# The order of two entries in SyncE's queue: the key swap and the back weights of a transformer kernel

### What is the reference?

```python
for l in range(L):                                    # L = 6
    x = attention(x, None,    ..., causal=True) + x   # self-attention, 128 keys
    x = attention(x, context, ..., causal=False) + x  # cross-attention, 2048 keys
    x = feedforward(x, ...) + x

def attention(...):
    q = (xn @ wq).reshape(b, n, 16, 64) ...
    k, v = split(kv @ wkv)                            # one key head, 64 wide
    k, v = concat(null_kv, k), concat(null_kv, v)
    sim = einsum('bhid,bjd->bhij', l2norm(q) * 4, l2norm(k) * 4)
    out = einsum('bhij,bjd->bhid', softmax(sim), v)
    return layernorm(out @ wo, out_g)
```

### Which lines change?

In the loop over layers 1 to 5, `swap(l * B + 1, 1)` stands two entries earlier: ahead of the wait for `ff_w2` and of the two DMAs of `back_weights(l)`.

```diff
@@ -389,9 +389,9 @@
                 context(l * B + 1)
                 swap(l * B, 0)
                 context(l * B + 2)
+                swap(l * B + 1, 1)
                 sp.wait_ge(sem("ff_w2"), l * B)
                 back_weights(l)
-                swap(l * B + 1, 1)
                 context(l * B + 3)
                 swap(l * B + 2, 0)
             swap(RUNS - 1, 1)
```

### What did one profiled run look like?

One profiled execution on the slowest core, in us unless ns is written; L12 is line 12 of the kernel. 1 busy time (PEld: TensorE's weight loads), 2 busy tenths in 40 slices (PEclk: granted clock), 3 DMA queues, 4 the chain that ended last, 5 costly groups with the idle time before them and its releaser, 6 DMA issues.

```text
span 2808.6 us, 44144 instructions
## 1 busy us (share of the span) xinstructions
PE 2519.6 (90%) x12652; PEld 1529.2 (54%) x12652; DVE 2314.1 (82%) x4427; ACT 2057.7 (73%) x3861; POOL 613.8 (22%) x392
## 2 busy tenths in 40 slices
PE   4799999989999998999998999998999999999776
PEld 2455555555555555555555555555555555555455
DVE  6688889888888887888887887887888887888876
ACT  2677877777877877778777877877787787788541
POOL 2312312312212213123123123122132131230000
PEclk7899999999999999999999999999999999999986
DMA  3000010000000001001001001001001001000000
GB/s 120 23 8 16 24 34 16 23 29 16 23 31 20 24 1 44 9 16 49 9 16 44 8 16 49 8 16 44 4 21 39 12 23 29 16 9 24 1 1 4
DMA packets 16661, 64.43 MB, mean 23 GB/s; under 512 B 2241, under 2 KB 7410, under 8 KB 11642
## 3 DMA queue, kind: packets, MB, share of 16 engines
q1 hardware_dynamic: 16378, 61.13, 6.8%
HBM read 48.25 MB, written 0.29 MB: 17 GB/s over the span
## 4 chain that ended last, share of the span: by engine, by line
DVE 32%; PE 28%; issue 21%; POOL 10%; ACT 7%; DMA 2%; DVEq 1%; SPq 0%; ACTq 0%; POOLq 0%
DVE PL L634 11%; POOL rn L420 7%; PE psS L1050 6%; PE psO L1098 4%; PE psO L1101 4%; PE psO L1099 4%; DVE rows_sb L613 3%; ACT P L888 3%; DVE rows_sb L605 3%; DVE oTs L618 2%; ACT PH L885 2%; DVE ss L568 2%; PE psL L1155 2%; POOL qs_all L461 2%; PE psL L1162 2%
## 5 line engine op out<-in xcount | busy, mean ns | idle before, releaser
L634 DVE TENSOR_TENSOR PL<-P,PH 128x512 fp32r<-128x512 f32 x1536 | 1126.4, 761 | 121.9 <-ACT P L888 67.9
L885 ACT ACTIVATE PH<-psS 128x512 fp32r<-128x512 f32 x1536 | 955.4, 622 | 155.7 <-PE psS L1050 134.2
L888 ACT ACTIVATE P<-psS 128x512 f32<-128x512 f32 x1536 | 964.2, 628 | 72.8 <-DVE PL L634 72.6
L1050 PE MATMUL psS<-QT,KT 128*128 128x512 f16 x3072 | 926.1, 385 | 0.8 <-ACT P L888 0.7
L1098 PE MATMUL psO<-PH,V 128*128 128x512 f32 x1536 | 880.7, 573 | 0.0
L1101 PE MATMUL psO<-PL,V 128*128 128x512 f32 x1536 | 608.3, 396 | 0.0
L1099 PE MATMUL psO<-PH,VL 128*64 128x512 f32 x1536 | 607.1, 395 | 0.0
L1050 PEld LDWEIGHTS psS<-QT,KT 128*128 128x128 f16 x3072 | 215.1, 99 | 339.5 <-issue 247.0
L1098 PEld LDWEIGHTS psO<-PH,V 128*128 128x128 f32 x1536 | 293.5, 191 | 181.3 <-issue 8.8
L1101 PEld LDWEIGHTS psO<-PL,V 128*128 128x128 f32 x1536 | 289.7, 189 | 154.1 <-issue 2.6
L420 POOL TENSOR_TENSOR rn<-ssc,neghalf 128x16 f32<-128x16 f32 (+2 forms) x73 | 235.6, 3228 | 354.2 <-DVE ssc L569 302.2
(11 more groups left out here) (365 smaller groups left out, 2844.2 us busy)
## 6 DMA issues: line engine op xcount, KB each, us to landing
ctx_sb<-ctxT SPq DMA_DIRECT2D x24, 1024.0 KB, 4.8
KT<-KT SPq DMA_DIRECT2D x48, 256.0 KB, 3.7
W<-wpack SPq DMA_DIRECT2D x6, 1280.0 KB, 6.3
W<-wpack SPq DMA_DIRECT2D x6, 1088.0 KB, 7.0
W<-wpack SPq DMA_DIRECT2D x6, 576.0 KB, 5.2
KT<-biasM SPq DMA_DIRECT2D x1, 1024.0 KB
W<-tail_w SPq DMA_DIRECT2D x1, 832.0 KB
P<-biasW SPq DMA_DIRECT2D x1, 512.0 KB
```

What stands on the lines that cost most here:

```text
L634: nc_v.tensor_tensor(PL[:, here, :], P[:, t % PSLOTS, :], PH[:, here, :], ALU.subtract).then_inc(sem("p_lo"), 1)
L885: nc_a.activation(PH[:, t % HSLOTS, :], bank, ACT.Exp, scale=SIM_SCALE).then_inc(sem("p_hi"), 1)
L888: nc_a.activation(P[:, t % PSLOTS, :], bank, ACT.Exp, scale=SIM_SCALE).then_inc(sem("ca_exp"), 1)
L1050: ins = mm(bank, keys[part], q, start=(part == 0), stop=(part == 1))
```

### How fast was the old version?

| what | value |
|---|---|
| time, median of 3 runs | 2809.85 us (2808.43 to 2814.73) |
| the profiled execution's own time | 2810.37 us |
| its span | 2808.6 us |
| mean granted TensorE clock | 0.971 |
| PE busy | 2519.6 us (90%) |
| DVE busy | 2314.1 us (82%) |
| ACT busy | 2057.7 us (73%) |
| POOL busy | 613.8 us (22%) |
| DMA, 64.43 MB, mean | 23 GB/s |
| swap DMA (KT<-KT, 256 KB, 48 of them), median from issue to landing | 3.7 us |
| back weights DMA (W<-wpack, 1280 KB, 6 of them), median from issue to landing | 6.3 us |
| granted clock, 600 to 625 / 630 to 632 / 632 to 634 / 636 to 638 us | 1.00 / 0.50 / 0.50 / 1.00 |

### What was predicted before the run?

The prediction took TensorE as the tightest engine, so late window starts are paid in full. Five stalled windows, 6.59 us for the first and 34.1 us together, off 2809.85 us gave 2776.0 us, range 2770 to 2785 us.

### What happened to the run time?

New time over old: 0.9915, so faster.

The changed kernel takes 2788.28 us (median of 4 runs, 2784.75 to 2789.28) against 2811.64 us before on the same chip: 0.9915 of the time, 95% interval 0.9898 to 0.9932. That is 23.4 us less. Forecast were 34 us less, and the measured time lies above the forecast range of 2770 to 2785 us. The profiled executions span 2787.6 and 2808.6 us.

A forecast was written before the change was run, and what follows sets the result against it.

The forecast's parts named there:

- the sign: Whole kernel: faster by over 0.2% with a chance of 0.95, within 0.2% with 0.04, slower with 0.01.
- the swap would leave right behind the turned keys: First of five window starts: swap leaves SyncE at about 614.4 us, lands at about 619 us; window begins at about 625 us.
- nothing would wait for the back weights: Back weights leave at 618.1 us as before and are first read some 14 steps into the next window.
- the misread cause: Five window starts: TensorE's standing of about 5 us each, 24.8 us in total, was put down to the late swap.
- the failed term: Window with the stall 113.28 us against 106.69 us for the plain one after it; over all five windows, 34.1 us saved.
- the right remainder: Milder form of the opposing outcome: some 2 us left at each of the five boundaries, giving 2786 us; no separate chance.
- The low clock after a stall of 5 us: After the idle stretch the granted clock is 0.50 of full speed from 630 to 634 us, and goes with the stall.

The follow-up runs named there:

- the swap between the wait and the weights: The kernel before, with the swap moved between SyncE's wait for the feed-forward and the back weights; 2803.37 us (0.9972).
- run 3: Not a follow-up: a cross-attention run inside the kernel, at whose start the loop over windows jumps back; query and front-part weights travel shortly before.
- run 21: Not a follow-up: a cross-attention run inside the kernel, at whose start the loop over windows jumps back; back weights travel shortly before.
- the weights out of the way: The changed kernel, with SyncE holding the back weights until the null scores of the next window are done; 2786.12 us (0.9903).

### Why was the prediction right about the sign and wrong about the size?

The main cause of the measured gain: five window starts, at which the loop over windows also jumps back, no longer have data in flight on the DMA engines while the jump is made. That jump and data together make the long wait is shown by the runs told below; that what waits is the fetch of the jump's instructions is read from the traces. TensorE's idle time at them fell from 24.8 us to 9.5 us in total, 15.4 us, and about 9 us more came from the stretch behind them, where the granted clock had been 0.50 and is now mostly 1.00. From even start to even start these five pairs of windows are together 24.7 us shorter; the profiled span is 21.0 us shorter and the median 23.4 us.

- The prediction said that the swap would leave right behind the turned keys, at about 614.4 us, and be there at about 619 us, well before the window starts, with the weights behind it. Right: it left 0.07 us behind the keys (616.53 us in this trace, where everything runs 2.1 us later), its last packet ended 3.5 us later, and TensorE was ready 7 us after that.
- It said that nothing would wait for the back weights. Right: with them held back until the next window had begun, over 9 us later, the kernel took 2786.1 us, no slower than the changed kernel's 2788.3 us.
- It took the standing of TensorE, 5 us five times, for the wait for the swap. Wrong, and this is the misread cause. With the swap early, but the weights sent across the jump, the waits were back at 4.65 to 5.08 us and the kernel took 2814.7 us, though the last packet of the swap had ended 11.7 to 12.1 us before the starts. With the same weights in flight and no jump at these starts the waits were 0.3 us (2799.4 us for the kernel, against 2798.2 us for the same loop with the weights not held). The late swap by itself, with the jump moved elsewhere, cost 2.3 to 2.8 us. In the kernel before, the swap was not the last to come: the matmul stood 3.1 to 3.5 us behind the last packet of the swap, against 0.8 to 1.0 us where it was; a 16 KB packet of instructions ended 2.2 us ahead of it. The late swap did its harm mostly as traffic: its packets were in flight until 1.4 to 1.8 us after TensorE was ready, those of the weights had ended before. The profile called the wait "issue", which names no releaser; the prediction supplied one.
- It valued a window without the stall at 106.69 us, the length of the plain window after it, and took 6.8 us in the mean off each of the five, 34 us in all. This is the failed term. A window that ends in the jump back is 108.0 to 108.5 us long with nothing else wrong (109.9 us in the fifth, where the clock fell again), so 9.5 us of the 34.1 us could not be had: the five distances between context loads went from 567.6 us to 543.0 us. The trace of before held the right comparison: at the five other odd starts, which jump without a late swap, TensorE waited 1.42 to 2.22 us, against 0.3 us at the even ones, and the windows that end there were 107.8 to 108.6 us long, 108.25 us in the mean. Valued against that, the change would have been put at 26 us.
- It named the right remainder for another reason: some 2 us left at each of the five starts, blamed on a late input, and 2786 us as the time. That this lies close to 2788.3 us is luck: no late input is left there. Holding the weights back left 1.38 to 2.04 us; moving the jump to the even starts took the odd starts to 0.3 us and put 2.4 to 3.0 us on nine even ones (2798.2 us). So the remainder is the jump.
- The low clock after a stall of 5 us and its end with the stall were forecast and seen: 0.50 between 630 and 634 us before, 1.00 at the same place of the changed kernel.

The Trainium skill, Runtime: NRT & Kernel Launch, section Instruction fetch mechanics, says that a taken branch whose target is outside the pages held forces a DMA fetch of the target before execution goes on. The traces agree: TensorE waited 1.4 to 3.0 us at the jumps with no large packets in flight when it was ready, 3.4 to 5.1 us at those with such packets, and 0.3 us at the same starts without a jump and without a late swap.

What stays open: that the 16 KB packet on queue 8 is the one TensorE waits for rests on its steady distance to the first matmul and on its absence at the starts within a pass; no run names its owner, and that the packet itself queues behind data is inferred from its time. With the swap between the wait and the weights the data ended about as long after TensorE was ready as before (1.2 to 1.4 us against 1.4 to 1.8 us), yet the waits were 3.4 to 3.9 us and not 4.8 to 5.1 us; that is not explained. Why a jump costs 1.9 us at odd and 2.6 us at even starts wasn't tried, but the traces show what goes with it: at the even jumps with waits of 2.39 to 3.00 us two packets of queue 8 lie in the 5.4 us ahead of the matmul, and at the three with 1.41 to 1.88 us, as at the odd ones, there is one. In the changed kernel's trace the windows behind the jumps at runs 3 and 21 were each 1.6 us longer, the clock having fallen there; why it falls after some such stops and not after others stays open too.

### What carries over to other kernels?

When a wait is put down to "issue", compare it with the same place in passes that have no such neighbour, and ask whether the loop jumps there: a stall with a late DMA beside it isn't shown to be that DMA's. Value a removed stall against a window that differs in that stall alone, here the other windows that end in a jump (107.8 to 108.6 us) and not the plain ones (106.7 us). Keep large transfers off the last microseconds ahead of a loop's jump back: 1.3 MB moved across it cost the whole gain of 23 us in a 2.8 ms kernel, while the same transfer across a start without a jump cost nothing.

### What did the runs show of the hardware that had not been expected?

- A jump back costs more while data passes. At the 15 jumps of the eight traces at which packets of 4 KB and more were in flight when TensorE was ready, they ended 1.2 to 2.2 us later and it waited 3.43 to 5.08 us; at the 62 others the last such packet had ended 0.8 us or more before, and it waited 1.38 to 3.00 us. VectorE stood still for 3.1 to 4.2 us at every jump of the eight traces and for 0.1 to 0.3 us at the same point of a start without one; the windows behind such a jump are no longer for it (106.67 us, as without a jump), unless the clock falls.
- The clock can fall after a stop of about 2 us. In the changed kernel the start of run 3, after a stop of 2.25 us, shows it, at the lower level for most of 4 us, and that window became 108.25 us long instead of 106.67 us:

```profile
412.40:414.40 2.00, 2.00 (x12) 0.85 (x13) 0.00 (x0) 1.09 (x2) 0.00 (x0) 0.66 0.02 8
414.40:416.40 2.00, 2.00 (x6) 1.01 (x5) 1.10 (x3) 0.87 (x2) 0.00 (x0) 0.50 0.01 4
```

  It fell so after the stop of 1.94 us at run 21 of the same trace too, and it stayed at 1.00 after the stops of 2.00 and 2.07 us at runs 9 and 13; with the weights out of the way it stayed there after 2.30 us. So the length of the stop alone does not decide it, and a jump costs either its 2 us or nearly 4 us.
- The name that the waits give such a jump says how long it was and not what ended it. In all eight traces the waits of up to 2.22 us at a window's start are put down to ScalarE, and the longer ones to "issue" or, with the late swap and no jump, to the DMA; at every jump ScalarE's last exponential ended 1.2 us behind TensorE's last matmul, and an ordinary start, after 0.3 us, doesn't wait for that exponential. The 19.7 us in 22 waits "for ACT" of the changed kernel are 9 of its 10 jumps and 13 ordinary starts of 0.3 to 0.4 us.
